# Another try's way with the context, and normalisation and transposition of x in one stage

### Which function is being tuned?

```python
def _layernorm(x, axis=-1, eps=1e-05):
    m = jnp.mean(x, axis=axis, keepdims=True)
    v = jnp.var(x, axis=axis, keepdims=True)
    return (x - m) / jnp.sqrt(v + eps)
...
    x = x + _L0_xattn_ref(_layernorm(x), ctx_512, ...)    # causal self-attention + attention to the raw context, 16 heads of 8
    x = x + _L0_ffn_ref(_layernorm(x), ...)               # 8 gated experts
    x = x + _L1_xattn_ref(_layernorm(x), ctx_512, ctx_512, ...)  # one head
    x = x + _L1_ffn_ref(_layernorm(x), ...)
    x = x + _L2_xattn_ref(_layernorm(x), ctx_512, ...)    # self-attention, MLP, then attention to the normalised context, MLP
    x = x + _L2_ffn_ref(_layernorm(x), ...)
    x = x + _L3_xattn_ref(_layernorm(x), ctx_512, ...)    # raw context, 16 heads
    x = x + _L3_ffn_ref(_layernorm(x), ...)
...
def _L2_xattn_ref(xx, ee, ...):
    x = _ln(xx, ln1_g, ln1_b)
    x = x + _mha(x, x, a1_..., causal=True)
    x = _ln(x, ln2_g, ln2_b)
    return x + _mha(x, ee, a2_..., causal=False)
# in _mha(x, y, ...):
        xn = _ln(x, lnx_g, lnx_b)
        yn = _ln(y, lny_g, lny_b)          # for a2, y is the context
        k = jnp.einsum('btc,hcd->bhtd', yn, wk)
        v = jnp.einsum('btc,hcd->bhtd', yn, wv)
```

### Which lines change?

The context is handed in a second time with its channels on the partitions (`ctxT`) and once in token tiles of 128 (`ctx_rows`); the host only lays the numbers out. `first_norm` loads the first directly, splits it without TensorE in buffers for all four batches, normalises and turns `x` beside that, and leaves the stores under way; they are waited for at the end of the L0 self-attention. The mean and the reciprocal standard deviation of every context token are taken on VectorE within the L0 cross-attention (`Moments`), put in device memory, loaded again broadcast over the partitions, and used by GpSimd beside the L0 experts (`ContextNorm`), which writes the L2 context there; the three L2 context stages are dropped. In the L0 cross-attention the first unit's keys are split by VectorE instead of GpSimd. `norm_turned` replaces the pair of stages for `x`. The diff, cut (unmarked lines of the old file are context; `first_norm` also builds the identity and has the same normalisation as `norm_turned`):

```diff
@@ new: norm_turned, in place of layernorm and transpose_tokens at nine places
+def norm_turned(nc, name, g, src, dst, outs):
...
+            @block.tensor
+            def _(pe):
+                for half in range(2):
+                    for n in range(4):
+                        t = half * 4 + n
+                        pe.wait_ge(normed, t + 1)
+                        mm = nc.tensor.transpose(g.bank[half][:, n * P:(n + 1) * P], dst[:, t, :], g.ident[:])
+                    mm.then_inc(turned, 1)
+
+            @block.vector
+            def _(dve):
+                for n in range(NT):
+                    nc.vector.bn_stats(stats[:, n, :], src[:, n, :]).then_inc(step, 1)
+                dve.wait_ge(step, NT)
+                for n in range(NT):
+                    nc.vector.bn_aggr(mv[:, n, :], stats[:, n, :]).then_inc(step, 1)
+                dve.wait_ge(step, 2 * NT)
+                nc.vector.tensor_scalar(rstd[:], mv[:, :, 1], EPS, None, ALU.add).then_inc(moments, 1)
+                dve.wait_ge(std_done, 1)
+                nc.vector.reciprocal(rstd[:], std[:]).then_inc(step, 1)
+                dve.wait_ge(step, 2 * NT + 1)
+                for n in range(NT):
+                    nc.vector.tensor_scalar(dst[:, n, :], src[:, n, :], mv[:, n, 0:1], rstd[:, n:n + 1],
+                                            ALU.subtract, ALU.mult).then_inc(normed, 1)
+                if n_cols:
+                    dve.wait_ge(cols_in, 32 * n_cols)
+                dve.wait_ge(turned, 2)
...
+            @block.scalar
+            def _(act):
+                act.wait_ge(moments, 1)
+                nc.scalar.activation(std[:], rstd[:], ACT.Sqrt).then_inc(std_done, 1)
+                if n_cols:
+                    act.wait_ge(cols_in, 32 * n_cols)
+                act.wait_ge(turned, 1)
...
+def first_norm(nc, name, g, x, xn, xnT, ctxT, tok_in, hi_lo, tok, one, ctx, stored):
...
             @block.sync
             def _(sp):
+                sp.wait_ge(set_, 1)
+                sp.dma_start(ctx.hi_one[:, CC, :], one[:]).then_inc(stored, 16)
                 for b in range(B):
+                    sp.wait_ge(hi_done, b + 1)
+                    sp.dma_start(ctx.hi_one[b, 0:CC, :], hi_lo[b][0:CC, :].bitcast(F32)).then_inc(stored, 16)
+                    sp.wait_ge(lo_done, b + 1)
+                    sp.dma_start(ctx.hi_lo[b, :, :], hi_lo[b][:].bitcast(F32)).then_inc(stored, 16)
+                for b in range(B):
                     sp.wait_ge(tok_lo, 2 * b + 2)
+                    sp.dma_start(ctx.tok[b, :, :, :], tok[b][:].bitcast(F32)).then_inc(stored, 16)
...
+                pool.wait_ge(set_, 1 + 2 * B)
+                for b in range(B):
+                    pool.wait_ge(tok_hi, b + 1)
+                    for dst, src in ((slice(KA, 2 * CC), slice(0, CC - 1)), (slice(KV - 1, KV), slice(CC - 1, CC))):
+                        nc.gpsimd.tensor_tensor(tok[b][:, :, dst], tok_in[:, b, :, src], tok[b][:, :, src].bitcast(F32),
+                                                ALU.subtract).then_inc(tok_lo, 1)
...
+            @block.tensor
+                for half in range(2):
+                    for n in range(4):
+                        t = half * 4 + n
+                        pe.wait_ge(step, 2 * NT + 1 + t + 1)
+                        mm = nc.tensor.transpose(g.bank[half][:, n * P:(n + 1) * P], xn[:, t, :], g.ident[:])
...
+            @block.scalar
+                for b in range(B):
+                    g.ctx_in[b].ready(act)
+                    nc.scalar.copy(hi_lo[b][0:CC, :], ctxT[0:CC, b, :]).then_inc(hi_done, 1)
+                g.tok_in.ready(act)
+                for b in range(B):
+                    nc.scalar.copy(tok[b][:, :, 0:CC], tok_in[:, b, :, :]).then_inc(tok_hi, 1)
...
+            @block.vector
+                for half in range(2):
+                    dve.wait_ge(turned, half + 1)
+                    nc.vector.tensor_copy(xnT[:, 0, half * 512:half * 512 + 512], g.bank[half][:]).then_inc(kept, 1)
+                for b in range(B):
+                    dve.wait_ge(hi_done, b + 1)
+                    nc.vector.tensor_tensor(hi_lo[b][CC:2 * CC, :], ctxT[0:CC, b, :], hi_lo[b][0:CC, :].bitcast(F32),
+                                            ALU.subtract).then_inc(lo_done, 1)
...
+class Moments:
...
+    def take(self, k, sem):
+
+        raw = self.raw.rearrange("p b t c -> p (b t) c")
+        for n in range(k * self.ROUND, min((k + 1) * self.ROUND, B * CT)):
+            r = self.tile(n)
+            self.nc.vector.bn_stats(self.stats[0:r, n, :], raw[0:r, n, :]).then_inc(sem, 1)
+
+    def join(self, k, sem):
+
+        for n in range(k * self.ROUND, min((k + 1) * self.ROUND, B * CT)):
+            r = self.tile(n)
+            self.nc.vector.bn_aggr(self.mv[0:r, n, :], self.stats[0:r, n, :]).then_inc(sem, 1)
+class ContextNorm:
...
+        self.n = [sb(f"n{b}", [P, TCE]) for b in range(B)]
+        self.mr = [sb(f"mr{b}", [P, 2, CT * P]) for b in range(B)]
+        self.hi_lo = [sb(f"hi_lo{b}", [P, TCE], F32R) for b in range(B)]
+        self.cols = sb("cols", [P, 2])
+        self.one = sb("one", [B, TCE])
+        for b in range(B):
+            if b == 0:
+                g.ctx_in[b].load(self.cols[:], cols)
+            g.ctx_in[b].load(self.n[b][:], src[b])
+            m = moments.rearrange("k b (o t) -> b o k t", o=1)[b]
+            g.ctx_in[b].load(self.mr[b][:], m.to_broadcast([P, 2, CT * P]))
+
+    def sync(self, sp, normed, stored):
+
+        sp.wait_ge(normed, 1)
+        sp.dma_start(self.ctx.hi_one[:, CC, :], self.one[:]).then_inc(stored, 16)
+        for b in range(B):
+            sp.wait_ge(normed, 1 + 5 * (b + 1))
+            sp.dma_start(self.ctx.hi_one[b, 0:CC, :], self.hi_lo[b][0:CC, :].bitcast(F32)).then_inc(stored, 16)
+            sp.dma_start(self.ctx.hi_lo[b, :, :], self.hi_lo[b][:].bitcast(F32)).then_inc(stored, 16)
+        sp.wait_ge(stored, 16 * (1 + 2 * B))
+
+    def gpsimd(self, pool, normed):
+
+        nc = self.nc
+        nc.gpsimd.memset(self.one[:], 1.0).then_inc(normed, 1)
+        pool.wait_ge(normed, 1)
+        for b in range(B):
+            n, hl, at = self.n[b], self.hi_lo[b], 1 + 5 * b
+            self.g.ctx_in[b].ready(pool)
+            nc.gpsimd.tensor_tensor(n[:], n[:], self.mr[b][:, 0, 0:TCE], ALU.subtract).then_inc(normed, 1)
+            pool.wait_ge(normed, at + 1)
+            nc.gpsimd.tensor_tensor(n[:], n[:], self.mr[b][:, 1, 0:TCE], ALU.mult).then_inc(normed, 1)
+            pool.wait_ge(normed, at + 2)
+            nc.gpsimd.tensor_scalar(n[:], n[:], self.cols[:, 0:1], self.cols[:, 1:2], ALU.mult, ALU.add).then_inc(normed, 1)
+            pool.wait_ge(normed, at + 3)
+            nc.gpsimd.tensor_copy(hl[:], n[:]).then_inc(normed, 1)
+            pool.wait_ge(normed, at + 4)
+            nc.gpsimd.tensor_tensor(hl[CC:P, :], n[CC:P, :], hl[CC:P, :].bitcast(F32), ALU.subtract).then_inc(normed, 1)
+            pool.wait_ge(normed, at + 5)
-def cross_units(nc, name, g, ctx, w, normT, yT, D, scale):
+def cross_units(nc, name, g, ctx, w, normT, yT, D, scale, moments, moments_stored):
...
+                    if u == 0:
+                        continue
...
+                pe.wait_ge(max_done, U * NS)
+                pe.wait_ge(spread, 4)
+                nc.tensor.transpose(p_s[0][0:2 * B * CT, 0:P], moments.out[:].rearrange("p k n -> p (k n)"), g.ident[:]).then_inc(spread, 1)
...
+                act.wait_ge(spread, 2)
+                nc.scalar.activation(moments.std[:], moments.out[:, 1, :], ACT.Sqrt).then_inc(spread, 1)
...
+                dve.wait_ge(evac_done, by_act[1 + len(CW)])
+                dve.wait_ge(q_done, 4)
+                nc.vector.tensor_scalar(KT[:], KF[:, T:T + TCE], mask[:, 1:2], None, ALU.mult).then_inc(first_turn, 1)
+                dve.wait_ge(first_turn, 1)
+                nc.vector.tensor_tensor(Kst[0][:], KF[:, T:T + TCE], KT[:].bitcast(F32), ALU.subtract).then_inc(k_done, 1)
+                moments.clear(measured)
+                dve.wait_ge(measured, 1)
...
+                            if u < ROUNDS:
+                                moments.take(u, measured)
+                                dve.wait_ge(measured, 1 + 2 * moments.ROUND * u + moments.ROUND)
+                                moments.join(u, measured)
+                            elif u == ROUNDS:
+                                dve.wait_ge(measured, 1 + 2 * B * CT)
+                                nc.vector.tensor_copy(moments.out[:, 0, :], moments.mv[:, :, 0]).then_inc(spread, 1)
+                                nc.vector.tensor_scalar(moments.out[:, 1, :], moments.mv[:, :, 1], EPS, None, ALU.add).then_inc(spread, 1)
...
+                if stored is not None:
+                    sp.wait_ge(stored, 16 * (1 + 3 * B))
...
+            if beside is not None:
+                @block.gpsimd
+                def _(pool):
+                    beside.gpsimd(pool, normed)
...
+                if beside is not None:
```

(134 more changed lines are left out.)

89 lines of the change are left out of this document (51 added, 38 removed).

### Where does the old version spend its time?

One profiled execution on the slowest core, in us unless ns is written; L12 is line 12 of the kernel. 1 busy time (PEld: TensorE's weight loads), 2 busy tenths in 40 slices (PEclk: granted clock), 3 DMA queues, 4 the chain that ended last, 5 costly groups with the idle time before them and its releaser, 6 DMA issues. The chain is left out here.

```text
span 2623.7 us, 36651 instructions
## 1 busy us (share of the span) xinstructions
PE 2089.5 (80%) x12644; PEld 1415.5 (54%) x12644; DVE 1469.3 (56%) x3375; ACT 1215.0 (46%) x2558; POOL 1230.6 (47%) x639
## 2 busy tenths in 40 slices
PE   1778999998777747615999999945699999999957
PEld 1555666664446425503777777633565555555436
DVE  2675777672445359474666666513456565656332
ACT  2553777774225127312666666612245454545412
POOL 1526555530004000000799999950047777777820
PEclk7886999998788669856999999976789999999978
DMA  6000000000113035015000000001400100000010
GB/s 207 1 26 13 1 14 1 1 1 7 30 64 111 8 77 131 15 41 189 1 1 20 20 1 1 1 14 33 110 0 1 26 1 13 13 1 0 1 65 9
DMA packets 54336, 83.55 MB, mean 32 GB/s; under 512 B 30348, under 2 KB 38428, under 8 KB 52464
## 3 DMA queue, kind: packets, MB, share of 16 engines
q1 hardware_dynamic: 54160, 81.30, 10.7%
HBM read 48.05 MB, written 20.64 MB: 26 GB/s over the span
## 5 line engine op out<-in xcount | busy, mean ns | idle before, releaser
L1183 POOL TENSOR_TENSOR l3cross_acc<-l3cross_PT,l3cross_acc 128x1024 f32<-128x1024 f32 (+1 forms) x176 | 417.8, 2374 | 78.4 <-ACT l3cross_PT L1348 55.1
L1183 POOL TENSOR_TENSOR l2cross_acc<-l2cross_PT,l2cross_acc 128x1024 f32<-128x1024 f32 (+1 forms) x176 | 419.5, 2384 | 25.5 <-POOL l2cross_acc L1183 0.4
L1399 DVE TENSOR_REDUCE l3cross_mx<-bank 128x1 f32<-128x400 f32 (+1 forms) x512 | 263.4, 562 | 139.9 <-PE bank L1278 134.0
L1348 ACT ACTIVATE l3cross_PT<-bank 128x512 f32<-128x512 f32 (+1 forms) x416 | 244.9, 599 | 195.2 <-PE bank L1268 184.5
L1006 DVE TENSOR_REDUCE l0cross_mx<-bank 128x1 f32<-128x400 f32 (+1 forms) x512 | 258.8, 565 | 127.4 <-PE bank L931 126.8
L1399 DVE TENSOR_REDUCE l2cross_mx<-bank 128x1 f32<-128x400 f32 (+1 forms) x512 | 267.1, 566 | 95.0 <-PE bank L1278 88.1
L1348 ACT ACTIVATE l2cross_PT<-bank 128x512 f32<-128x512 f32 (+1 forms) x416 | 245.9, 599 | 116.8 <-PE bank L1268 107.8
L974 ACT ACTIVATE l0cross_PT<-bank 128x512 f32<-128x512 f32 (+1 forms) x416 | 228.6, 605 | 109.6 <-PE bank L922 109.2
L1250 PE MATMUL bank<-l3cross_PT,l3cross_raw 128*64 128x512 f32 (+1 forms) x832 | 200.1, 634 | 0.7 <-ACT l3cross_PT L1348 0.7
L931 PE MATMUL bank<-l0cross_K,l0cross_Q 128*128 128x400 f32 (+1 forms) x512 | 184.0, 393 | 9.5 <-POOL l0cross_K L850 8.9
L1278 PE MATMUL bank<-l3cross_hi_lo,l3cross_Qh 128*128 128x400 f32 (+1 forms) x512 | 180.3, 390 | 12.4 <-DVE l3cross_mx L1399 10.9
(11 more groups left out here) (541 smaller groups left out, 4093.1 us busy)
## 6 DMA issues: line engine op xcount, KB each, us to landing
ctx_tok<-split_tok SPq DMA_DIRECT2D x4, 1248.0 KB
l1cross_tok<-ctx_tok SPq DMA_DIRECT2D x4, 1248.0 KB
ctx_tok<-l2split_tok SPq DMA_DIRECT2D x4, 1248.0 KB
l2self_Q<-l2self_HIQ SPq DMA_DIRECT2D x32, 128.0 KB, 2.5
l2self_K<-l2self_HIK SPq DMA_DIRECT2D x32, 128.0 KB, 2.5
ctx_hi_lo<-split_hi_lo SPq DMA_DIRECT2D x4, 801.0 KB
l0cross_hi_lo<-ctx_hi_lo SPq DMA_DIRECT2D x4, 801.0 KB, 4.3
l1cross_hi_lo<-ctx_hi_lo SPq DMA_DIRECT2D x4, 801.0 KB
```

Of the source, the lines that this page charges most:

```text
L1183: nc.gpsimd.tensor_tensor(o[0:r, :, :], x, y, ALU.add).then_inc(added, 1)
L1348: nc.scalar.activation(PT[0:r, tile % NP, 2 * hp:2 * hp + 2, :].rearrange("p h q -> p (h q)"), p_st[n % 3][0:r, :], ACT.Exp, scale=scale). ...
L1399: nc.vector.tensor_reduce(mx[u % 2][:, j, a, c:c + 1], p_s[s_at % 3][:, 0:CW[c]], AX.X, ALU.max).then_inc(max_done, 1)
```

### How fast was the old version?

| | |
|---|---|
| time, median of 3 executions | 2618.2 us (2615.36 to 2618.87) |
| the profiled execution: its own time | 2625.43 us |
| its span | 2623.7 us |
| PE busy | 2089.5 us (80%) |
| VectorE (DVE) busy | 1469.3 us (56%) |
| ScalarE (ACT) busy | 1215.0 us (46%) |
| GpSimd (POOL) busy | 1230.6 us (47%) |
| granted TensorE clock, mean | 0.879 |
| DMA, mean over the span | 32 GB/s |

### What was expected?

TensorE was taken to bound attentions and experts, but mostly to idle in the short stages changed. Start -34, L2 -78, joined stages -20, L0 cross-attention +0, experts +10 gave -122, so 2496 us, range 2470 to 2525.

### Faster or slower?

The edit saved 4.8% of the run time.

The changed kernel took 2491.91 us (median of 4 executions, 2481.3 to 2499.6) against 2618.53 us before: the ratio is 0.9516, with a 95% interval of 0.9478 to 0.9554. A second set of executions gave 2488.3 us (2477.33 to 2492.71) against 2620.24 us, ratio 0.9501 (0.9484 to 0.9519).

A forecast was written before the change was run, and what follows sets the result against it.

The forecast's parts named there:

- L2 context: In L2, the context's normalisation and split (70 us) and issuing its loads (8.2 us) go: 78 us saved.
- Joined stages: Transposition overlaps its normalisation: about 1.7 us at ten places, 1.5 us more at four with gain columns; some 20 us saved.
- Start: Before the L0 self-attention, which began at 65.1 us: shorter first stage, stores running beside the self-attention; about 34 us saved.
- the stage ends near 31: First stage: loads near 18 us, then ScalarE casts and GpSimd's four differences, ending near 31 us.
- L0 cross-attention: Moments' cost and first keys' gain there cancel: net 0 us.
- The 5 us given back by the first keys: L0 cross-attention: first keys leaving GpSimd (4.3 + 3.6 us) give back as much as the 5 us of moments seen.
- the moments, priced at +5 us on the path: L0 cross-attention: moments add about 10 us of VectorE work, 5 us of it counted as seen.
- L0 experts: ContextNorm's 10 MB, about 36 us, queue ahead of the first experts' weights, which land some 10 us later: +10 us.
- GpSimd's share: ContextNorm's GpSimd work, about 17 us a batch, 68 us, fits inside the L0 experts' 91.6 us where GpSimd was idle.

The follow-up runs named there:

- the first trace: Profile of the changed kernel's fastest execution among its first four, nothing further edited: 2481.3 us, with a span of 2479.3 us.
- the longer trace: Changed kernel with each joined stage made into the old pair again, except the first: 2507.67 us; its L3 cross-attention took 661.4 us.
- the shorter one: Changed kernel with the L2 context made the old way, as three L2 stages: 2556.59 us; its L3 cross-attention took 646.5 us.

### Why was the prediction right in its total, and which of its terms were not?

The time was forecast as 2496 us, in 2470 to 2525, and measured as 2491.9 and 2488.3. The main cause of the 127 to 132 us is that the normalisation and split of the L2 context no longer stand alone between two stages of L2. With that work put back in L2, all else as changed, the kernel took 2556.6 us instead of 2488.3: 68 us of the gain. The old start put back cost 28.4 us, the old pairs of stages 19.4 us. Together these are 116 us, of which about 4 belong to a load that only the kernel with the old start has; about 15 more come from the L0 cross-attention, read from its stretches in the traces (10.3 us from three changed numbers in its schedule, 4.7 from the first keys on VectorE). That makes some 127 us. The 68 us already have the longer L0 experts taken off.

- **L2 context, forecast -78 us: right.** It was said that everything from 1143.4 to 1213.1 us and 8.2 us of issuing ahead of it would go one for one. With the old stages back, 69.5 us returned, and the wait ahead was 7.9 us instead of 0.5; the L0 experts gave 4.5 us back. The long attention behind was as fast either way (549.2 and 548.7 us), so nothing was won or lost through TensorE's clock there.
- **Joined stages, forecast -20 us: right.** The pairs put back at ten places cost 19.4 us. The forecast's own terms, 1.7 us at ten places and 1.5 us more at four, add up to 23 and not 20.
- **Start, forecast -34 us, measured -25.9 us: too much.** The failed step is "the stage ends near 31": it took the last arithmetic for the stage's end. The arithmetic was done at 29.3 us, but SyncE was still issuing stores until 38.8 us: the issue of one store took 1.6 to 2.7 us once others were under way, and not the 0.4 to 0.6 us of the first ones. With the four last stores issued in the next stage the self-attention began at 33.3 us.
- **L0 cross-attention, forecast 0, measured -14 us: missed.** The 5 us given back by the first keys were right: the stretch up to the first maxima went from 54.1 to 49.4 us, and in it TensorE's wait for these keys from 8.9 to 3.8 us, as their two instructions took 2.9 us on VectorE and 7.9 on GpSimd. They were not put back by themselves. But the moments, priced at +5 us on the path, cost nothing there: VectorE was busy for 280.4 us in the units with them and 270.0 without, as the forecast of 10 us of work said, and the units took 352.4 and 352.3 us. VectorE had the room. And the three step numbers that the diff also changes, the places in a unit's schedule of the row sums, the row maxima and the next batch's values, were not priced at all: with them put back the units took 362.7 instead of 352.4 us. They remove a wait of TensorE, 13.0 us in 12 places, for a bank that ScalarE was still reading; with what other waits gained and lost, TensorE waits 8.7 us less than before.
- **L0 experts, forecast +10 us, measured +5.2 us: half.** The mechanism was right: the first expert's weights were waited for 18.6 us instead of 13.4, behind 10 MB of context loads, and without those loads it was 13.4 us again. The rate was taken from the old split stage, 261 GB/s, an average over a stage with waits (by which 10 MB take 38 us, not the 36 that were said); in the trace after, these loads moved at mostly 370 to 440 GB/s. By an estimate from these rates some 7.6 of the 10 MB had moved when the weights were asked for, 20 us after the loads' own issue, and the rest took the 5 us that TensorE waited longer.
- **GpSimd's share, forecast 68 us and hidden: hidden, and smaller.** It took 56.6 us, as the scaling step took 1.69 us and not the 4.34 us of the nearest row. VectorE did not slow it, with 3.58 us for a difference over 128x1602 where 3.6 was priced, and it did not slow VectorE: the product of the gated halves took 688 ns with and without it. The Trainium skill, in "SBUF — State Buffer", section "SBUF: two separate sides", says that VectorE and GpSimd exclude each other on a shared port when VectorE has two SBUF inputs; the VectorE instructions of this stage read one input from a PSUM bank, and their unchanged times agree.

So the total came out within 4 to 8 us in part by luck: 8 us too much were forecast for the start, against 14 too little for the L0 cross-attention and 5 for the experts. Part of what the first trace shows beyond the medians (144 us against 127 to 132) is none of these: the L1 experts took 45.9 us before and 38.8 after with the same work, at a mean granted clock of 0.75 and 0.89, and with other edits, which leave them alone, they took 38.8 to 42.3 us.

### What carries over to other kernels?

Work for a later stage that can be had early belongs beside a stage in which its engine is idle, and it is worth the length of the stages it leaves, issue of their loads included; its cost here was that its transfers stood in the queue ahead of the next stage's weights (5 us). When a stage's arithmetic is shortened, look at what else keeps the stage open, and above all at stores that SyncE (the engine that issues the transfers) has yet to issue. And price every changed number in a diff, since three step numbers in a schedule gave here more than the first keys' move to a faster engine.

### What did the runs show of the hardware that was not expected?

- Issuing a store took 0.4 to 0.6 us with little ahead of it and 1.6 to 2.7 us once others were under way. It is not the size: stores of 400 KB each took 0.48 us as the first and 1.56, 2.67 and 2.03 us as the later ones. The issuing engine, not only the data, is then late.
- GpSimd's tensor-scalar instruction over 128x1602 elements took 4341 ns with one operation and a rounded (fp32r) output, and 1686 ns with two operations and a plain f32 output. The rounded output alone does not do it: over 128x256 elements with one operation it took 929 ns with a rounded and 930 ns with a plain output.
- The same L3 cross-attention took up to 15 us more or less from one trace to another, with the mean granted clock (0.92 to 0.95 over the stretch). Of the two levels that the gate grants, 1.2 and 2.4 GHz, the lower one was held for a larger part in the longer ones, and mostly in short drops in the middle of dense work: the clock was 0.96 in 40 us after 40 us of the longer trace and 1.00 in the shorter one. The Trainium skill, in "TensorE: Matmul & The Clock Gate", section "What's actually happening", says that the number of slow matmuls at a kernel's start is "run-variable"; what differs here lies behind the start of the stage. Why the drops come in one execution and not in another was not settled.
- The spread of a kernel's executions is itself not steady. The changed kernel's spread over 18 us and 15 us in two sets; those of the kernel before over 4, 6 and 31 us in three sets, the slowest of them, 2643 us, at a mean granted clock of 0.843 where the others had 0.880 to 0.883.
